# A tuned attention-and-FFN block kernel on one core: the first load split, the last FFN layer in pieces of 256, 128 and 128 tokens, and a new order of work on four engines

## The chip, the cores and the metric

One core of a Trainium2 chip runs the whole kernel. The metric is the device time of one execution in microseconds (us). The engines are TensorE (PE), VectorE (DVE), ScalarE (ACT), GpSimd (POOL) and SyncE (SP), which issues most of the DMA transfers.

## The reference, cut to what matters

```python
x = data                                  # (2, 1024, 128): 2048 tokens of 128
x = x + LN(attn(LN(x)))                   # batches of 256 tokens
x = x + LN(ffn(LN(x)))

def attn(data):
    normed = data * rsqrt(max(sum(data * data), 1e-12))
    sim = einsum('bnd,bmd->bnm', normed, normed)
    counter = softplus(sum(relu(sim)) @ W1 + b1)
    return concat([data, counter]) @ W2
def ffn(x):                               # weights of -1, 0, 1 and a scale per column
    h = silu(x @ w1.T * s1) * (x @ w2.T * s2)     # 128 -> 512
    h = gelu(h @ h1.T * sh1)                      # 512 -> 512
    h = gelu(h @ h2.T * sh2)                      # 512 -> 512
    return h @ w3.T * s3                          # 512 -> 128
```

The attention's batch axis is 2 here: each row sums the ReLU of its products with the 1024 tokens of its batch.

## The kernel before, in words

The 2048 tokens are four groups g of 512 (GT = 4 tiles of 128), two groups to a batch b. Every float value that goes into a product is split into a float16 high half and a float16 low half, so that a product is two or three float16 matmuls that add up in PSUM.

Stages, for the whole kernel, in the names of the program:

- ln0(g) and n_rows(g): statistics of x[:, g], the scaled rows (group 0 on ScalarE, 1 on VectorE, 2 and 3 on POOL), n_transpose on TensorE, then n_high (ScalarE) and n_low (VectorE).
- similarity(b, [i]) computes tile i's 128 rows against all 1024 of its batch into one of two pairs of PSUM banks, and relu_sums(b, [i]) on ScalarE sums their ReLU. The "first ReLU sum" is relu_sums(0, [0]).
- counter(g), then the softplus of the group: z_size, softplus_exp, z_positive, softplus_ln on ScalarE (exp and log need a table load of their own), softplus_sum, softplus_hi, softplus_low on VectorE. attn_data(g) and attn_counter(g) are the two products with W2; scale_data(g) on VectorE stands between them. attn_moments, residual and moments2 are the two layer norms and the first residual; rstd_pow on POOL computes the inverse roots, and shift(g) there what norm2(g) on ScalarE needs (groups 2 and 3).
- a_transpose, a_high, a_low, and the FFN: up(g, [m]) into ps_up, silu on ScalarE, gate on VectorE, up_hi on ScalarE, gate_low on VectorE; hidden(layer, g, [m]) for two layers of four blocks m, each into one of two PSUM banks (ps_two) in turn. gelu(layer, g, [m]) on ScalarE writes a float16 high half (line 513) and then the float value (line 517) from the same bank, and hid_low on VectorE makes the low half (line 1073). hidden's next turn in that bank waits for line 517. down(g) is the last product, ffn_out, ffn_moments and result the last layer norm and residual, and SP stores the result.
- weights_high, weights_scaled, weights_low and weights_rest prepare the weights. The low halves of the weights (weights_low) are read only in the general branch (`ffn(True)`), which these ternary weights don't take.

Each engine's program is a list written out by hand: near line 520 for ScalarE, 837 and 914 for TensorE, 1217 for VectorE, 369 for POOL. Nothing reorders it at run time, so a step that waits holds up all behind it on its engine. The last group's second FFN layer runs in two halves h of 256 tokens:

```python
halves = (0, 1) if layer == 1 and g == G - 1 else (None,)
```

At its end ScalarE loads the table of the square root and computes both halves' roots (last_root), and VectorE takes the reciprocal (result).

Of the kernel before, what the change touches and what calls it, by code (L numbers as in the profile page):

```python
# [22 lines left out]
ACT = mybir.ActivationFunctionType  # L23
# [6 lines left out]
P = 128  # L30
# [11 lines left out]
def build(nc, data, identity, cols, attn_w, up_w, h1_w, h2_w, w3_w, s3_row, out):  # L42
# [21 lines left out]
    with ExitStack() as ctx:  # L64
# [36 lines left out]
        root3 = sb("root3", [P, GT])  # L101
# [26 lines left out]
        sink = sb("sink", [P, 2 * G * M + M])  # L128
# [9 lines left out]
        x_in = [sem(f"x_in{g}") for g in range(G)]  # L138
        ident_in, cols_in, aw_in, s3_in, up_in, h1_in, h2_in, w3_in = (
# [63 lines left out]
        hid_lo_ready = sem("hid_lo_ready")  # L203
        down_ready = sem("down_ready")
# [23 lines left out]
        def half_cols(h):  # L228

            return slice(0, GW) if h is None else slice(h * GW // 2, (h + 1) * GW // 2)  # L230

        def tiles(h):

            return range(GT) if h is None else range(h * GT // 2, (h + 1) * GT // 2)

        turns = []
        last_downs = []
        for b in range(B):
            last = (b + 1) * BG - 1
            for layer in range(2):  # L240
                for g in range(b * BG, last + 1):
                    halves = (0, 1) if layer == 1 and g == G - 1 else (None,)
                    for h in halves:
                        for m in range(M):
                            if layer == 1 and g == last and m == 2:
                                if b == B - 1:
                                    last_downs.append(("down", last, 0) if h == 1 else ("down", last - 1, None))
# [3 lines left out]
            (turns if b < B - 1 else last_downs).append(("down", last, None if b < B - 1 else 1))  # L251
# [44 lines left out]
        def _(sync):  # L296
            sync.dma_start(x[:, 0], x_dram[0]).then_inc(x_in[0], 16)
# [21 lines left out]
            sync.wait_ge(out_stored, 16 * (BG + 2 * (G - BG)))  # L319
# [3 lines left out]
        def _(pool):  # L323
# [14 lines left out]
            def rstd_pow(n, g):  # L338

                pool.wait_ge(base_ready[n], g + 1)  # L340
                nc.gpsimd.tensor_tensor(rstd[:, n - 1, g], base[:, n - 1, g], neg_half[:, 0:GT],  # L341
# [29 lines left out]
            pool.wait_ge(pool_step, step(nc.gpsimd.memset(neg_half[:], -0.5)))  # L371
            n_rows(2)
            n_rows(3)
            row_length(0)
            row_length(1)
# [7 lines left out]
            rstd_pow(1, 3)  # L383
            rstd_pow(2, 2)
            shift(2)
            rstd_pow(2, 3)
# [3 lines left out]
            rstd_pow(3, 2)  # L390

# [1005 lines left out]
```

## Time and profile before

| | |
|---|---|
| median of 3 runs | 136.36 us (136.33 to 136.47) |
| the profiled execution's own time | 136.29 us |
| its span in the trace | 134.5 us |
| busy: TensorE, VectorE, ScalarE, POOL | 119.1, 118.3, 107.8, 21.4 us |
| granted TensorE clock, mean of the span | 0.984 of full speed |

The time of an execution holds 1.8 us more than its span. Busy shares are averages over stages with different limits, so the rows further on are read by stage. Durations of neighbouring instructions on one engine overlap by about 0.1 us, so what a step costs on a full engine is the distance from its start to the next one's.

### The profile page before, as it was taken

The numbers are of one execution on the slowest core, as the hardware profiler recorded it, in microseconds if no ns is written. First come the engines' busy times: TensorE is split into PE (matmuls) and PEld (weight loads), VectorE is DVE, ScalarE is ACT, GpSimd is POOL, SyncE is SP. The second block draws the span as 40 slices with busy tenths as digits, with TensorE's granted clock in tenths as the row PEclk, the third lists the DMA queues.
The fourth block names the chain that finished last, engine by engine and source line by source line (L and its number), as shares of the span: only waits on it lengthen the run. The fifth ranks groups of instructions, "written<-read, shape, count | busy, mean of one in ns | idle before, by whom it ended". The sixth has DMA issues, their size and how long they took to land.

```text
span 134.5 us, 2389 instructions
## 1 busy us (share of the span) xinstructions
PE 119.1 (89%) x741; PEld 63.1 (47%) x741; DVE 118.3 (88%) x383; ACT 107.8 (80%) x190; POOL 21.4 (16%) x40
## 2 busy tenths in 40 slices
PE   6999899997996789799999999999999999999700
PEld 2343364752653325454434448447444444778500
DVE  0889999989999999899999999899897999488780
ACT  3357999999999999998789779897688777747810
POOL 2000392004232000040270050000000250021000
PEclk9999999999999999999999999999999999999985
DMA  4899500000000000000000000000000002202001
GB/s 146 256 284 399 168 0 0 5 0 2 0 0 0 0 5 0 2 0 0 5 0 0 0 0 5 0 0 0 0 5 5 0 0 78 78 5 78 0 28 59
DMA packets 3757, 5.43 MB, mean 40 GB/s; under 512 B 416, under 2 KB 1824, under 8 KB 3744
## 3 DMA queue, kind: packets, MB, share of 16 engines
q1 hardware_dynamic: 3744, 5.25, 11.7%
q8 instruction: 8, 0.13, 0.4%
q14 instruction: 5, 0.04, 0.1%
HBM read 4.20 MB, written 1.05 MB: 39 GB/s over the span
## 4 chain that ended last, share of the span: by engine, by line
PE 47%; ACT 34%; DVE 9%; issue 7%; POOL 0%; DVEq 0%; ACTq 0%; POOLq 0%
PE ps_two L745 15%; PE ps_two L748 15%; ACT relu_sink L424 9%; PE ps_row L908 5%; ACT ho_hi L502 3%; ACT silu_f L490 3%; PE ps_up L745 3%; PE ps_up L748 3%; ACT gelu_f L517 2%; ACT z_abs L460 2%; DVE stats L966 2%; ACT z_pos L466 1%; ACT he_hi L513 1%; ACT z_abs L472 1%; PE ps_two L818 1%
## 5 line engine op out<-in xcount | busy, mean ns | idle before, releaser
L341 POOL TENSOR_TENSOR rstd<-base,neg_half 128x4 f32<-128x4 f32 x11 | 13.7, 1247 | 85.0 <-DVE base L976 85.0
L745 PE MATMUL ps_two<-he_hi,w_hi 128*128 128x512 f16 (+1 forms) x80 | 25.4, 336 | 0.6
L748 PE MATMUL ps_two<-he_lo,w_his 128*128 128x512 f16 (+1 forms) x80 | 25.4, 336 | 0.0
L748 PE MATMUL ps_two<-ho_lo,w_his 128*128 128x512 f16 x64 | 24.3, 379 | 0.0
L745 PE MATMUL ps_two<-ho_hi,w_hi 128*128 128x512 f16 x64 | 24.3, 379 | 0.0
L517 ACT ACTIVATE gelu_f<-ps_two,colk 128x512 f32<-128x512 f32 (+1 forms) x36 | 22.9, 636 | 0.0
L513 ACT ACTIVATE ho_hi<-ps_two,colk 128x512 f16<-128x512 f32 (+1 forms) x20 | 12.0, 600 | 6.3 <-PE ps_two L748 6.2
L424 ACT ACTIVATE relu_sink<-ps_up 128x1024 f32<-128x1024 f32 x16 | 16.4, 1032 | 0.7 <-PE ps_up L678 0.7
L513 ACT ACTIVATE he_hi<-ps_two,colk 128x512 f16<-128x512 f32 x16 | 11.0, 690 | 5.1 <-PE ps_two L748 5.0
L745 PE MATMUL ps_up<-a_hi,w_hi 128*128 128x512 f16 x32 | 12.1, 378 | 2.6 <-DVE gate_f L1095 1.3
L676 PE MATMUL ps_up<-n_hi 128*128 128x512 f16 x32 | 12.2, 382 | 2.0 <-ACT relu_sink L424 1.5
L1073 DVE CUSTOM_DVE_ANT_0 ho_lo<-gelu_f,ho_hi 128x512 f16<-128x512 f32 (+1 forms) x20 | 11.2, 580 | 1.9 <-ACT gelu_f L517 1.9
L1095 DVE SCALAR_TENSOR_TENSOR gate_f<-ps_up,colk,silu_f 128x512 f32<-128x512 f32 x16 | 11.7, 749 | 0.6
L677 PE MATMUL ps_up<-n_lo,n_hi 128*128 128x512 f16 x32 | 12.1, 379 | 0.0
L678 PE MATMUL ps_up<-n_hi,n_lo 128*128 128x512 f16 x32 | 12.1, 379 | 0.0
L748 PE MATMUL ps_up<-a_lo,w_hi 128*128 128x512 f16 x32 | 12.1, 378 | 0.0
L1101 DVE SCALAR_TENSOR_TENSOR ho_lo<-ho_hi,gate_f 128x512 f16<-128x512 f16 x16 | 10.5, 685 | 1.5 <-ACT ho_hi L502 1.5
L745 PEld LDWEIGHTS ps_two<-he_hi,w_hi 128*128 128x128 f16 x80 | 7.8, 97 | 7.9 <-issue 1.7
L748 PEld LDWEIGHTS ps_two<-he_lo,w_his 128*128 128x128 f16 x80 | 7.8, 98 | 5.6
L1073 DVE CUSTOM_DVE_ANT_0 he_lo<-gelu_f,he_hi 128x512 f16<-128x512 f32 x16 | 10.2, 687 | 0.0
L745 PEld LDWEIGHTS ps_two<-ho_hi,w_hi 128*128 128x128 f16 x64 | 6.2, 97 | 8.4 <-issue 2.3
L966 DVE BATCH_NORM_STATS2 stats<-x 128x6 f32<-128x128 f32 x32 | 6.9, 280 | 3.4 <-DMA x<-data 3.4
(132 smaller groups left out, 248.1 us busy)
## 6 DMA issues: line engine op xcount, KB each, us to landing
wf<-h_w SPq DMA_DIRECT2D x2, 1024.0 KB, 9.4
x<-data SPq DMA_DIRECT2D x4, 256.0 KB, 3.2
wf<-up_w SPq DMA_DIRECT2D x1, 512.0 KB, 5.7
out<-x SPq DMA_DIRECT2D x2, 256.0 KB, 2.0
out<-x SPq DMA_DIRECT2D x4, 128.0 KB, 1.7
wf<-w_w SPq DMA_DIRECT2D x1, 256.0 KB, 10.7
aw<-attn_w SPq DMA_DIRECT2D x1, 128.0 KB, 3.7
ident<-identity SPq DMA_DIRECT2D x1, 64.0 KB, 3.3
```

The costliest lines, as they stand in the source:

```text
L341: nc.gpsimd.tensor_tensor(rstd[:, n - 1, g], base[:, n - 1, g], neg_half[:, 0:GT], ALU.pow).then_inc(rstd_ready[n], 1)
L424: nc.scalar.activation(relu_sink[:, n % 2], pair, ACT.Relu, accum_out=rows[:, b, i:i + 1]).then_inc(relu_done, 1)
L513: nc.scalar.activation(dst[:, g % BG, m, half_cols(h)], src, ACT.Gelu, scale=scale[:, m:m + 1]).then_inc(hid_hi_ready, 1)
L517: nc.scalar.activation(gelu_f[:, n % 4, half_cols(h)], src, ACT.Gelu, scale=scale[:, m:m + 1]).then_inc(gelu_done, 1)
L676: nc.tensor.matmul(dst, n_hi[:, r], n_hi[:, c], start=True, stop=False)
L677: nc.tensor.matmul(dst, n_hi[:, r], n_lo[:, c], start=False, stop=False)
L678: mm = nc.tensor.matmul(dst, n_lo[:, r], n_hi[:, c], start=False, stop=True)
L745: nc.tensor.matmul(dst, w_hi[:, w], hi, start=first, stop=False)
L748: return nc.tensor.matmul(dst, w_for_lo, lo, start=False, stop=last)
L1073: return nc.vector.tensor_tensor_reduce(dst, src, hi, LO_SCALE, 0.0, ALU.subtract, ALU.max, sink[:, n:n + 1])
L1095: nc.vector.scalar_tensor_tensor(out=gate_tile(n), in0=up_bank(m, 1), scalar=by, in1=silu_f[:, n % 4], op0=ALU.mult, op1=ALU.mult).then_in ...
L1101: nc.vector.scalar_tensor_tensor(out=ho_lo[:, g % BG, m], in0=ho_hi[:, g % BG, m], scalar=-LO_SCALE, in1=gate_tile(n), op0=ALU.mult, op1=A ...
```

## The change

**The first load.** x[:, 0] comes in two transfers, tiles 0 and 1 on SP's queue, tiles 2 and 3 on ScalarE's. Its statistics and scaled rows follow in two parts.

**The last group's second FFN layer** runs in pieces of 256, 128 and 128 tokens. For the second and third piece ScalarE writes only the float GELU; VectorE casts the high half from it (new line) and then makes the low half. POOL computes the inverse roots of the first two pieces with pow, ScalarE and VectorE only the third's. SP stores three pieces.

**The order** of the lists of four engines is new. Among the moves: weights_high(1) and (2) and weights_scaled(2) later on ScalarE; softplus of group 3 from ahead of gelu(0, 0, .) to behind gelu(0, 1, [2]), with attn_data(3) and attn_counter(3) behind a_transpose(2) on TensorE; a_transpose(2), up(2, [0]) and up(2, [1]) ahead of hidden(1, 0, [1]); statistics of group 1 ahead of inverse_root(0), and one warm-up matmul more ahead of the first transpose; weights_high(4) ahead of attn_moments(0), and scale_data(1) behind it, on VectorE.

```diff
+        PIECES = ((0, 2), (2, 3), (3, 4))
...
-            sync.dma_start(x[:, 0], x_dram[0]).then_inc(x_in[0], 16)
+            sync.dma_start(x[:, 0, 0:GT // 2], x_dram[0][:, 0:GT // 2]).then_inc(x_in[0], 16)
...
-                for half in range(2):
-                    sync.wait_ge(half_ready, 2 * g + half + 1)
-                    t = slice(half * GT // 2, (half + 1) * GT // 2)
+                for h, ts in enumerate(PIECES if g == G - 1 else ((0, 2), (2, 4))):
+                    sync.wait_ge(half_ready, 2 * g + h + 1)
+                    t = slice(*ts)
...
+            rstd_pow(3, 3, 0)
+            rstd_pow(3, 3, 1)
...
-                    nc.scalar.activation(dst[:, g % BG, m, half_cols(h)], src, ACT.Gelu,
-                                         scale=scale[:, m:m + 1]).then_inc(hid_hi_ready, 1)
+                    if not h:
+                        nc.scalar.activation(dst[:, g % BG, m, half_cols(h)], src, ACT.Gelu,
+                                             scale=scale[:, m:m + 1]).then_inc(hid_hi_ready, 1)
...
+            nc.scalar.dma_start(x[:, 0, GT // 2:GT], x_dram[0][:, GT // 2:GT]).then_inc(x0_rest_in, 16)
             nc.scalar.preload_act_table_set("sqrt_and_others")
...
-            z_size(3)
+            up_hi(1, 0)
             silu(1, [2])
             silu(1, [3])
-            nc.scalar.preload_act_table_set("natural_log_exp_and_others")
-            softplus_exp(3)
-            z_positive(3)
-            softplus_ln(3)
             nc.scalar.preload_act_table_set("gelu_and_others")
             gelu(0, 0, [0])
...
             gelu(0, 1, [1])
+            norm2(2)
             gelu(0, 1, [2])
+            nc.scalar.preload_act_table_set("natural_log_exp_and_others")
+            softplus_exp(3)
+            a_high(2)
+            softplus_ln(3)
+            nc.scalar.preload_act_table_set("gelu_and_others")
             gelu(0, 1, [3])
...
+                    if h:
+                        pe.wait_ge(last_hi_ready, (h - 1) * M + k + 1)
+                    else:
+                        pe.wait_ge(hid_hi_ready, hid_index(1, g, k, h) + 1)
...
                     dve.wait_ge(gelu_done, n + 1)
+                    if h:
+                        nc.vector.tensor_copy(src[:, g % BG, m, half_cols(h)],
+                                              gelu_f[:, n % 4, half_cols(h)]).then_inc(last_hi_ready, 1)
+                        dve.wait_ge(last_hi_ready, (h - 1) * M + m + 1)
                     scaled_low(dst[:, g % BG, m, half_cols(h)], gelu_f[:, n % 4, half_cols(h)], src[:, g % BG, m, half_cols(h)], n).then_inc(hid_lo_ready, 1)
```

ScalarE, from the last SiLUs of group 1 to the first GELU, before (ho_hi is up_hi, z_abs is the softplus of group 3):

```order
L502 ACTIVATE ho_hi<-gate_f 128x512
L460 ACTIVATE z_abs<-ps_row,col,colk 128x512
L490 ACTIVATE silu_f<-ps_up,colk 128x512 x2
L581 ACT_TABLE_LOAD
L472 ACTIVATE z_abs<-z_abs 128x512
L466 ACTIVATE z_pos<-ps_row,col,colk 128x512
L477 ACTIVATE z_abs<-z_abs 128x512
L585 ACT_TABLE_LOAD
L513 ACTIVATE he_hi<-ps_two,colk 128x512
```

and where the load, the exp and the log stand in the change, between gelu(0, 1, [2]) and gelu(0, 1, [3]) (nrm is norm2(2), a_hi is a_high(2)):

```order
L456 ACTIVATE nrm<-x,shift,rstd 128x128 x4
L520 ACTIVATE he_hi<-ps_two,colk 128x512
L524 ACTIVATE gelu_f<-ps_two,colk 128x512
L604 ACT_TABLE_LOAD
L478 ACTIVATE z_abs<-z_abs 128x512
L487 ACTIVATE a_hi<-ps_row 128x512
L483 ACTIVATE z_abs<-z_abs 128x512
L608 ACT_TABLE_LOAD
L520 ACTIVATE he_hi<-ps_two,colk 128x512
```

One table load stood between the last SiLU and the softplus and one behind it; now one stands behind the last SiLU, and two more around the softplus.

VectorE's end before, from the last low half on (the statistics, centring and base of the first half stand ahead of this):

```order
L1073 ISA ho_lo,sink<-gelu_f,ho_hi 128x256
L1073 ISA sink 128x1
L1118 TENSOR_TENSOR y<-ps_row,s3b 128x256
L966 BN_STATS stats<-y 128x6 x2
L969 BN_AGGR mv<-stats 128x2 x2
L976 TENSOR_SCALAR base<-mv 128x2
L1046 TENSOR_TENSOR y<-y,mv 128x256
L1135 RECIPROCAL rstd<-root 128x2
L1140 SCALAR_TENSOR_TENSOR x<-y,rstd,x 128x128 x2
```

and in the change, from the second piece's y on, all behind the last low half; the one-tile statistics to centring stand there once more, for the third piece, behind the two results, and after them come a result, the reciprocal and the last result:

```order
L1154 TENSOR_TENSOR y<-ps_row,s3b 128x128
L987 BN_STATS stats<-y 128x6 x2
L990 BN_AGGR mv<-stats 128x2 x2
L997 TENSOR_SCALAR base<-mv 128x2
L1078 TENSOR_TENSOR y<-y,mv 128x256
L1154 TENSOR_TENSOR y<-ps_row,s3b 128x128
L987 BN_STATS stats<-y 128x6
L990 BN_AGGR mv<-stats 128x2
L997 TENSOR_SCALAR base<-mv 128x1
L1078 TENSOR_TENSOR y<-y,mv 128x128
L1176 SCALAR_TENSOR_TENSOR x<-y,rstd,x 128x128 x2
```

The moments of the first piece have moved from ahead of the last low halves to behind all of them.

## Rows read from the trace of the kernel before

**Rows 1.** The page's first part: busy us (share of the span) xinstructions of each engine.

```profile
PE 119.1 (89%) x741; PEld 63.1 (47%) x741; DVE 118.3 (88%) x383; ACT 107.8 (80%) x190; POOL 21.4 (16%) x40
```

**Rows 2.** Windows: length, busy of PE, PEld, DVE, ACT, POOL, PEclk, DMA share, GB/s.

```profile
40.00:50.00 10.00, 7.37 (x42) 3.58 (x40) 9.70 (x24) 9.97 (x17) 1.01 (x1) 1.00 0.01 2
58.09:115.13 57.04, 56.77 (x316) 27.63 (x314) 53.91 (x161) 46.71 (x82) 9.37 (x10) 1.00 0.03 10
115.13:127.60 12.47, 11.61 (x129) 9.71 (x127) 9.30 (x42) 8.88 (x19) 1.38 (x1) 1.00 0.07 24
```

**Rows 3.** Timeline, start: start us, us, engine, line, op [idle before <-releaser].

```profile
3.36 0.87 DVE L966 BATCH_NORM_STATS2 stats<-x 128x6 f32<-128x128 f32 x4 [3.36 <-DMA x<-data]
...
11.80 1.02 ACT L424 ACTIVATE relu_sink<-ps_up 128x1024 f32<-128x1024 f32 x1 [0.68 <-PE ps_up L678]
```

**Rows 4.** A window while x[0] lands, columns as above.

```profile
2.50:3.00 0.50, 0.50 (x3) 0.17 (x2) 0.00 (x0) 0.00 (x0) 0.00 (x0) 1.00 1.06 406
```

**Rows 5.** Timeline, VectorE: the start of attn_moments(0).

```profile
30.33 0.89 DVE L966 BATCH_NORM_STATS2 stats<-ps_two 128x6 f32<-128x128 f32 x4 [0.19 <-PE ps_two L711]
```

**Rows 6.** Timeline, ScalarE: softplus of group 3 to the first GELU.

```profile
51.83 1.28 ACT L581 ACT_TABLE_LOAD   x1
53.12 0.63 ACT L472 ACTIVATE z_abs<-z_abs 128x512 f32<-128x512 f32 x1
...
54.96 1.28 ACT L585 ACT_TABLE_LOAD   x1
56.25 0.69 ACT L513 ACTIVATE he_hi<-ps_two,colk 128x512 f16<-128x512 f32 x1
```

**Rows 7.** Timeline: gate(0,0), hid_low(0,0,[0]), the start of hidden(1,0,[1]).

```profile
43.57 0.75 DVE L1095 SCALAR_TENSOR_TENSOR gate_f<-ps_up,colk,silu_f 128x512 f32<-128x512 f32 x1
...
58.52 0.68 DVE L1073 CUSTOM_DVE_ANT_0 he_lo<-gelu_f,he_hi 128x512 f16<-128x512 f32 x1
...
70.55 0.38 PE L745 MATMUL ps_two<-he_hi,w_hi 128*128 128x512 f16 x1
```

**Rows 8.** Timeline: turns of hidden(1,3,.) in pieces of 256 tokens.

```profile
121.61 0.27 PE L748 MATMUL ps_two<-he_lo,w_his 128*128 128x256 f16 x1
122.03 0.27 PE L745 MATMUL ps_two<-he_hi,w_hi 128*128 128x256 f16 x1
```

**Rows 9.** Timeline, VectorE: from the last low half to the end.

```profile
126.61 0.42 DVE L1073 CUSTOM_DVE_ANT_0 ho_lo<-gelu_f,ho_hi 128x256 f16<-128x256 f32 x1 [0.24 <-ACT gelu_f L517]
...
127.61 0.42 DVE L1118 TENSOR_TENSOR y<-ps_row,s3b 128x256 f32<-128x256 f32 x1 [0.57 <-PE ps_row L821]
128.07 0.49 DVE L966 BATCH_NORM_STATS2 stats<-y 128x6 f32<-128x128 f32 x2
128.47 0.30 DVE L969 BATCH_NORM_AGGREGATE mv<-stats 128x2 f32<-128x6 f32 x2
128.81 0.17 DVE L976 TENSOR_SCALAR base<-mv 128x2 f32<-128x2 f32 x1
128.88 0.42 DVE L1046 TENSOR_TENSOR y<-y,mv 128x256 f32<-128x256 f32 x1
...
130.14 0.61 DVE L1140 SCALAR_TENSOR_TENSOR x<-y,rstd,x 128x128 f32<-128x128 f32 x2
```

**Rows 10.** DMA, 130.7 to 132.3 (last store: us to landing), then 132.3 to 134.4.

```profile
q8 instruction: 1, 0.02, 6.0%
out<-x SPq DMA_DIRECT2D x1, 128.0 KB, 3.3
...
q1 hardware_dynamic: 9, 0.01, 2.4%
```

**Rows 11.** Groups by form: busy us, mean ns | idle before.

```profile
L1163 DVE SCALAR_TENSOR_TENSOR w_lo<-wf,w_hi 128x1024 f16<-128x1024 f32 x5 | 6.0, 1214 | 0.0
L1024 DVE CAST sp_hi<-sp 128x512 f16<-128x512 f32 x4 | 1.7, 425 | 0.1
L341 POOL TENSOR_TENSOR rstd<-base,neg_half 128x4 f32<-128x4 f32 x11 | 13.7, 1247 | 85.0 <-DVE base L976 85.0
```

More of the change, by code:

```diff
@@ L241, in build @@
                 for g in range(b * BG, last + 1):
-                    halves = (0, 1) if layer == 1 and g == G - 1 else (None,)
-                    for h in halves:
+                    pieces = range(len(PIECES)) if layer == 1 and g == G - 1 else (None,)
+                    for h in pieces:
                         for m in range(M):
@@ L844, in ffn @@
                 up(0, general, [3])
-                counter(3)
+                attn_counter(2)
                 up(1, general, [0])
                 up(1, general, [1])
+                counter(3)
                 up(1, general, [2])
@@ L860, in ffn @@
                 hidden(0, 1, general, [3])
+                a_transpose(2)
+                attn_data(3)
                 hidden(1, 0, general, [0])
+                up(2, general, [0])
+                up(2, general, [1])
+                attn_counter(3)
                 hidden(1, 0, general, [1])
-                a_transpose(2)
                 hidden(1, 0, general, [2])
@@ L977, in moments_plus, with ln0_stats @@
                                         ALU.add).then_inc(base_ready[n], 1)
+            stats_step = {}
+            def ln0_stats(g):
+                dve.wait_ge(x_in[g], 16)
+                for t in range(GT):
+                    if g == 0 and t == GT // 2:
+                        dve.wait_ge(x0_rest_in, 16)
+                    stats_step[g] = step(nc.vector.bn_stats(stats[:, 0, g % 2, t], x[:, g, t]))
             def ln0(g):
-                dve.wait_ge(x_in[g], 16)
-                moments(0, g, x[:, g])
+                for t in range(GT):
+                    dve.wait_ge(vec_step, stats_step[g] - (GT - 1) + t)
+                    e = step(nc.vector.bn_aggr(mv[:, 0, g, t], stats[:, 0, g % 2, t]))
+                dve.wait_ge(vec_step, e)
                 var = mv[:, 0, g, :, 1]
@@ L1271, in _ @@
             gate(1, 1)
+            attn_moments(2)
             gate_low(0, 2)
             gate_low(0, 3)
-            scale_data(2)
-            weights_low(2)
+            gate_low(1, 0)
             gate(1, 2)
             gate(1, 3)
-            softplus_sum(3)
-            softplus_hi(3)
-            scale_data(3)
-            softplus_low(3)
-            attn_moments(2)
-            hid_low(0, 0, [0])
-            hid_low(0, 0, [1])
-            gate_low(1, 0)
+            residual(2)
+            weights_low(1)
+            weights_low(2)
             gate_low(1, 1)
@@ L1288, in _ @@
             gate_low(1, 3)
+            hid_low(0, 0, [0])
+            moments2(2)
+            weights_high(5)
+            hid_low(0, 0, [1])
             hid_low(0, 0, [2])
             hid_low(0, 0, [3])
-            residual(2)
-            attn_moments(3)
-            moments2(2)
-            weights_high(4)
+            weights_low(3)
             hid_low(0, 1, [0])
+            weights_low(4)
             hid_low(0, 1, [1])
+            scale_data(3)
+            a_low(2)
+            softplus_sum(3)
+            softplus_hi(3)
+            softplus_low(3)
             hid_low(0, 1, [2])
             hid_low(0, 1, [3])
-            weights_high(5)
-            weights_low(3)
-            weights_low(4)
-            weights_low(5)
+            attn_moments(3)
+            gate(2, 0)
+            residual(3)
+            moments2(3)
             hid_low(1, 0, [0])
-            residual(3)
-            a_low(2)
-            moments2(3)
+            gate(2, 1)
             hid_low(1, 0, [1])
@@ L1340, in _ @@
             result(0)
-            hid_low(0, 3, [1])
+            result(1)
             hid_low(0, 3, [2])
```

222 lines of the change are left out of this document (119 added, 103 removed).

## The prediction, made before the change was run

> **What bounds the kernel now.** I read the busy line first: TensorE 119.1 of 134.5 us, VectorE 118.3, ScalarE 107.8 [rows 1]. No engine has much air, so I read the windows by stage [rows 2]. From 40 to 50 us ScalarE and VectorE are full (9.97 and 9.70 of 10) while TensorE works 7.37 of 10: the two set the pace, with activations and elementwise work. From 58.09 to 115.13 TensorE is busy for 56.77 of 57.04 us: it sets the pace alone. From 115.13 to 127.60, the last group's second FFN layer, TensorE stalls again, and from there to 134.5 it has nothing to do: VectorE's last layer norm and the last store are the end. So the change can gain at the start, in the stalls before 58 us, and in the tail. In the dense stage nothing is gained, only handed on.
>
> **The start.** The statistics of x[0] start at 3.36, when it has landed, the first ReLU sum at 11.80 [rows 3]. The change loads the first half on SP's queue and the second on ScalarE's. While x[0] lands the DMA engines are full (share 1.06) [rows 4], and 256 KB at 406 GB/s take 0.65 us, so the first half comes 0 (the two interleave) to 0.3 us earlier. The second transfer is issued ahead of ScalarE's first table load, which nobody waits for until 5 us. ln0_stats(1), 0.8 us, now stands ahead of inverse_root(0), which costs group 0 about 0.5, but ln0(1) is ready earlier, and one more warm-up matmul stands ahead of the first transpose (0.2). Group 1's n_lo, which the first sum waits for, comes 0 to 0.6 us earlier; I take 0.4.
>
> **The middle: two ledgers.** A step's price here is the distance from its start to the next one's on a full engine, which is its duration less about 0.08 of overlap. VectorE: ahead of attn_moments(0) the change takes out weights_low(1) (1.13, a row of 1.21 [rows 11]) and scale_data(1) (0.6) and puts in weights_high(4) (1.2). With the start and two short waits gone it is there at about 29.0, against 30.33 [rows 5]. But it waits there for attn_counter(0), and TensorE, after the first sum of batch 1 ends near 24.95, still has the flag and attn_data(0) (1.5), counter(1) (0.5), a sum (1.3), attn_data(1) (1.3) and attn_counter(0) itself (0.8): 30.35. The lead is gone, and both scale_data(1) and scale_data(2) now come between there and gate(0,0): 1.2 us, so gate(0,0) moves from 43.57 [rows 7] to about 44.9. ScalarE: weights_high(2) (0.95) leaves the ReLU phase, yet counter(1) makes z_size(1) wait 0.7 and the late a_transpose and sums eat the rest; the first SiLU starts near 43.4 instead of 42.78, and silu(0,2) waits for gate(0,0).
>
> The largest piece of the middle is the softplus of group 3. Before, it lies ahead of the first GELU: z_size 0.66, a table load from 51.83, exp, ReLU and log from 53.12 to 54.96 (1.84), then the GELU's own load [rows 6]. The change moves it behind gelu(0,1,2), and moves up_hi(1,0) (0.53) ahead: 0.66 + 1.31 + 1.84 - 0.53 = 3.28 us less ahead of the first GELU, which with the lags above starts near 55.05 instead of 56.25. It is not free behind: there are two loads instead of one, so ScalarE has 1.31 us more in all. VectorE reaches hid_low(0,0,0) late: from gate(0,0) on, four gate_low(1,.) (2.4), residual(2) (1.16) and weights_low(1) (1.13) have come ahead of it and softplus(3) with its scaling (2.3) and scale_data(2) (0.6) have gone: +1.8 on top of +1.3, from 58.52 [rows 7] to about 61.5. hidden(0,1,0) waits for gate_low(1,3) and ends near 61.45 instead of 63.28, while attn_data(3) and attn_counter(3) (1.3 of TensorE) are still to come: a lead of 0.5.
>
> Then ScalarE from 55.05: eight GELU pairs 9.2, three up_hi 1.6, z_size and ReLU 1.3, norm2(2) 1.56 with 0.4 of waiting for POOL's shift, two loads 2.6, exp, log and a_hi(2) 1.7: gelu(0,1,3) ends at 73.5, a_hi(2) at 70.5. TensorE has run out at 69.95, waits 1.3 for a_lo(2), and starts hidden(1,0,1) at 73.65. Before, it started at 70.55 [rows 7], without a_transpose(2) (0.5) and up(2,0), up(2,1) (1.73), which the change puts ahead: like for like 72.8. So the middle comes out 0.85 late. A dozen hand-overs on this path are each rounded up by 0.02 to 0.05; I take half, **+0.4 us**, with bounds -2.0 and +1.2. From there gate, gate_low and hid_low stay ahead of TensorE by the same ledger, so it is passed on whole.
>
> On the table loads: the row shows 51.83 + 1.28 = 53.11 and the exp at 53.12 (the page's chain has the same), so a load costs 1.28 and nothing behind it [rows 6]. The Trainium skill, "ScalarE: Activation LUTs", What ACT_TABLE_LOAD costs, adds a drain of 1.38 to each switch; by it the extra load would cost 2.66, and the sum would be about 139.2. The trace does not bear it out.
>
> **The tail,** counted at an equal start of hidden(1,3,0,.). ScalarE: before, each turn of 256 tokens has a high half and a float GELU, and TensorE's next turn but one waits for the second (122.03, after 121.61) [rows 8]. In the change the turns after the first four have 128 tokens, 0.44 of TensorE each, one GELU of about 0.36. hidden(1,3,1,1) waits for the last pair of the first piece (0.7), the others 0.1 to 0.2, so the last GELU ends near 127.0 against 126.6: +0.4. VectorE gets eight casts and four more low halves: a cast of 128 tokens lies between 0.17 (an operation of two columns [rows 9]) and 0.43 (a cast of 512 [rows 11]); a quarter of the way up gives 0.24. A low half is 0.29, on the line through 0.42 for 256 and 0.68 for 512 [rows 7, 9]. They fit in, about 0.47 a pair, until the last: it issues its end at 127.55. Then comes the list that the last of the order listings above shows, all on VectorE. From the spacing of the 256-token rows [rows 9]: y 0.21; statistics of two tiles 0.40, aggregates 0.34, base 0.08, centring 0.34; y 0.21; one tile 0.31 + 0.19 + 0.08 + 0.21 = 0.79; two results 0.53; 0.79 again; a result 0.27; reciprocal and result 0.54. Together 4.5: the end at 132.05, against 130.14 + 0.61 = 130.75, where moments(3,0) were done before the last product: **+1.3**. POOL's pow takes 1.01 to 1.40 for four columns, 1.25 on average [rows 11], and is not known for two and one: 0 to 0.5 of waiting, I take 0.2. The last store carries 64 KB instead of 128. One of its DMA engines serves an instruction packet first, nine packets of the store come behind it, after 132.3, and the store lands after 3.3 us [rows 10]; they took some 0.8 us, and half of them saves 0.4. Tail: +1.3 + 0.2 - 0.4 = **+1.1**, bounds -0.3 and +1.8.
>
> **The sum.** 136.29 (this profiled execution: span 134.5 and 1.8 around it) + 0.4 + 1.1 = 137.8. The median of the runs is 136.36, so the difference of 0.07 does not matter.
>
> **The rivals.**
> The middle pays for the tail (faster): if VectorE is not held at attn_moments(0), because TensorE reaches attn_counter(0) by 29, and ScalarE keeps the 3.28 us, the first GELU starts at or before 53.0 and the 2.6 us that TensorE idles between 40 and 50 shrink. Then the middle is worth up to -2.0, and the time is 136.3 - 2.0 + 1.1 = 135.4. It decides where the lead at the first turn of hidden(1,3,.) passes 1.1 us. For it: the idle TensorE of 40 to 50 [rows 2]. Against it: VectorE, full in the same rows, gets more work ahead, not less. 22%.
> The store lands like the others: if no instruction packet meets the last store, it lands in 1.7 instead of 2.9, and the time is 137.8 - 1.2 = 136.6. 13%.
> More waits: pow 0.5 late, the middle at its upper bound: 136.3 + 1.2 + 1.4 = 138.9. 13%.
> The drain behind each table load: 139.2 by one more of 1.4 us ahead of a_hi(2). In rows it would be a gap behind L581's load, and there is none. 2%.
> My forecast keeps 50%.
>
> **The numbers.** A measurement of this kernel can tell about 0.2%, 0.27 us, from no change. Faster by more: the first rival and a little of the second, 0.25. Within it: most of the second, 0.11. Slower: 0.64. The likeliest case's own range is 137.0 to 138.5. To hold eight in ten it must reach both first rivals: 135.2 to 139.0.
>
> **What would show it.** Right: VectorE idle over 1 us ahead of attn_moments(0); first GELU near 55; a TensorE gap near 70 ahead of up(2,0); after the last low half an unbroken VectorE list of about 4.5 us, against 3.1 from the last y now. Wrong: hidden(1,3,0,.) starting before 114.0, or VectorE's list under 3.7 us because its parts ran while it waited for the last GELUs, or a last store that lands in under 2 us.

## The result and the profile after

The changed kernel takes 136.74 us in the median of 20 runs (136.39 to 137.46), the kernel before, run beside it, 136.56 (134.52 to 137.60). The ratio on record is 1.0054, with a 95% interval of 1.003 to 1.0079: slower by 0.54%, some 0.7 us.

That ratio takes only the fast executions, those within 1.5% of the fastest of their kernel, and by one execution of before at 134.52 us this limit falls at 136.54, with eleven of its twenty above it. Over all twenty of each, the medians are 0.18 us apart and the means 0.30 (136.82 and 136.53), which is about two standard errors (0.33). The kernel before also ran 45 times beside the experiments, without counting one of 431.76 us, with a mean of 136.46. So, by these comparisons, the change is slower by 0.2 to 0.7 us. The forecast was 137.8 and slower, 1.4 above the median before. The direction is as forecast, though close to the noise; the size is half at most.

The profiled execution of the change took 136.45 us, 134.7 of it span, so it stands 0.3 below its median.

The page's first part, where [rows 1] stood before:

```profile
PE 118.7 (88%) x773; PEld 62.5 (46%) x773; DVE 120.7 (90%) x401; ACT 108.4 (81%) x190; POOL 22.9 (17%) x42
```

VectorE has 2.4 us more to do than before and ScalarE 0.6: eight casts and smaller portions on the one; on the other a table load more, and eight GELUs of 128 tokens in place of eight of 256. TensorE's sum hardly changes (118.7, 119.1 before). The windows of [rows 2], cut at the same places of the program (the first turn of hidden(1,3,.) now starts at 114.44):

```profile
40.00:50.00 10.00, 7.99 (x48) 4.12 (x48) 9.82 (x25) 9.87 (x16) 1.01 (x1) 1.00 0.01 2
58.09:114.44 56.35, 55.08 (x323) 27.35 (x322) 52.76 (x150) 48.21 (x82) 7.25 (x9) 1.00 0.03 10
114.44:126.91 12.47, 11.72 (x159) 10.20 (x157) 10.43 (x53) 7.72 (x19) 1.38 (x1) 1.00 0.07 22
```

Between 40 and 50 us TensorE is busy for 7.99 us instead of 7.37. In the long stage it idles 1.27 us instead of 0.27. In the last turns VectorE is busy for 10.43 of 12.47 us instead of 9.30. The start and attn_moments(0), against [rows 3, 5], in the timeline:

```profile
3.25 0.87 DVE L1007 BATCH_NORM_STATS2 stats<-x 128x6 f32<-128x128 f32 x4 [3.25 <-DMA x<-data]
...
11.42 1.02 ACT L430 ACTIVATE relu_sink<-ps_up 128x1024 f32<-128x1024 f32 x1 [0.29 <-PE ps_up L691]
...
29.11 0.89 DVE L987 BATCH_NORM_STATS2 stats<-ps_two 128x6 f32<-128x128 f32 x4 [0.24 <-PE ps_two L724]
```

The first ReLU sum is 0.38 us earlier, as forecast (0.4). Single profiles scatter here: over all runs of this case it starts between 11.35 and 11.67 in the ten kernels with the change's start and the split load, and between 11.80 and 11.96 in the three with the start of before. attn_moments(0) starts at 29.11 after a wait of 0.24, where I had forecast 30.35 after a wait of over 1 us. Its releaser, TensorE, in the timeline of the same stretch (lines 721 to 724 are the products of attn_data and attn_counter, 712 is counter, 689 starts a sum of ReLUs):

```profile
25.12 0.23 PE L721 MATMUL ps_two<-aw_hi,n_hi 128*128 128x128 f16 x1
...
25.75 0.22 PE L724 MATMUL ps_two<-aw_hi,n_lo 128*128 128x128 f16 x1
25.81 0.62 PE L712 MATMUL ps_row<-ident,rows 128*128 128x128 f32 x4
26.27 0.38 PE L689 MATMUL ps_up<-n_hi 128*128 128x512 f16 x1
...
27.57 0.22 PE L721 MATMUL ps_two<-aw_hi,n_hi 128*128 128x128 f16 x1
...
28.24 0.22 PE L721 MATMUL ps_two<-aw_hi,sp_hi 128*128 128x128 f16 x1
```

attn_data(0) takes from 25.12 to 25.81: 12 products, 0.69 us. attn_data(1) takes from 27.57 to 28.24: 0.67. From the softplus of group 3 to the first GELU, against [rows 6], on ScalarE:

```profile
52.35 1.28 ACT L590 ACT_TABLE_LOAD   x1
53.65 0.69 ACT L520 ACTIVATE he_hi<-ps_two,colk 128x512 f16<-128x512 f32 x1
...
66.37 1.28 ACT L604 ACT_TABLE_LOAD   x1
67.67 0.63 ACT L478 ACTIVATE z_abs<-z_abs 128x512 f32<-128x512 f32 x1
68.20 0.58 ACT L487 ACTIVATE a_hi<-ps_row 128x512 f16<-128x512 f32 x1
68.68 0.62 ACT L483 ACTIVATE z_abs<-z_abs 128x512 f32<-128x512 f32 x1
69.31 1.28 ACT L608 ACT_TABLE_LOAD   x1
70.61 0.69 ACT L520 ACTIVATE he_hi<-ps_two,colk 128x512 f16<-128x512 f32 x1
```

The first GELU starts 2.6 us earlier. Each load is followed by the next operation 1.30 us after its start, so a switch costs the 1.28 of its row. And the rows that answer to [rows 7] (gate(0,0), hid_low(0,0,[0]), and on TensorE the first product that needs a_lo(2), then hidden(1,0,[1])):

```profile
43.22 1.41 DVE L1127 SCALAR_TENSOR_TENSOR gate_f<-ps_up,colk,silu_f 128x512 f32<-128x512 f32 x2
...
59.60 0.68 DVE L1105 CUSTOM_DVE_ANT_0 he_lo<-gelu_f,he_hi 128x512 f16<-128x512 f32 x1
...
69.76 0.38 PE L758 MATMUL ps_up<-a_hi,w_hi 128*128 128x512 f16 x1 [1.27 <-DVE a_lo L1110]
...
72.15 0.38 PE L758 MATMUL ps_two<-he_hi,w_hi 128*128 128x512 f16 x1
```

The forecast wait of TensorE for a_lo(2) is there (1.27, forecast 1.3), but everything stands 1.3 to 1.5 us earlier than forecast. Like for like, hidden(1,0,[1]) leads by 0.65 us (72.8 before, 72.15 now), and hidden(1,3,0,.) by 0.69. VectorE's tail, against [rows 9], from the last pairs of cast and low half on:

```profile
126.03 0.22 DVE L1143 CAST ho_hi<-gelu_f 128x128 f16<-128x128 f32 x1
126.28 0.29 DVE L1105 CUSTOM_DVE_ANT_0 ho_lo<-gelu_f,ho_hi 128x128 f16<-128x128 f32 x1
...
126.80 0.29 DVE L1105 CUSTOM_DVE_ANT_0 ho_lo<-gelu_f,ho_hi 128x128 f16<-128x128 f32 x1
...
127.01 0.29 DVE L1154 TENSOR_TENSOR y<-ps_row,s3b 128x128 f32<-128x128 f32 x1
127.22 0.48 DVE L987 BATCH_NORM_STATS2 stats<-y 128x6 f32<-128x128 f32 x2
...
129.36 0.61 DVE L1176 SCALAR_TENSOR_TENSOR x<-y,rstd,x 128x128 f32<-128x128 f32 x2
...
130.86 0.35 DVE L1176 SCALAR_TENSOR_TENSOR x<-y,rstd,x 128x128 f32<-128x128 f32 x1
```

After the last low half comes an unbroken list, 127.01 to 131.67: 4.66 us, forecast 4.5. Counted from the first turn of hidden(1,3,.), VectorE ends after 17.23 us, against 15.62 before: +1.61. Behind VectorE's end the span has 3.03 us left, against 3.75: -0.7. So by the two profiles the part ahead of the tail gave 0.7 us and the tail cost 0.9. The -0.7 is the least certain of these: the same tail leaves 2.8 to 3.7 us in other runs (table under run 10).

### The profile page after: what moved, and what is told of

It is laid out like the page before. It is cut to its first block, busy times and chain, and to the rows that moved or that the text cites. A ratio compares the mean times of both kernels' runs of the same rounds, so it can differ in the third digit from the quotient of the medians.

```text
span 134.7 us, 2498 instructions
## 1 busy us (share of the span) xinstructions
PE 118.7 (88%) x773; PEld 62.5 (46%) x773; DVE 120.7 (90%) x401; ACT 108.4 (81%) x190; POOL 22.9 (17%) x42
## 4 chain that ended last, share of the span: by engine, by line
PE 50%; ACT 29%; DVE 9%; issue 8%; DMA 2%; ACTq 0%
PE ps_two L758 15%; PE ps_two L761 14%; ACT relu_sink L430 4%; ACT gelu_f L524 4%; PE ps_up L758 3%; ACT ho_hi L508 3%; PE ps_up L761 3%; ACT he_hi L520 3%; ACT silu_f L496 3%; PE ps_up L689 3%; PE ps_up L691 2%; PE ps_up L690 2%; ACT z_pos L472 2%; DMA x<-data 2%; ACT z_abs L466 1%
## 5 line engine op out<-in xcount | busy, mean ns | idle before, releaser
L345 POOL TENSOR_TENSOR rstd<-base,neg_half 128x4 f32<-128x4 f32 (+2 forms) x13 | 14.4, 1111 | 92.0 <-DVE base L997 92.0
L758 PE MATMUL ps_two<-he_hi,w_hi 128*128 128x512 f16 (+2 forms) x96 | 26.1, 308 | 0.7 <-ACT gelu_f L524 0.4
L761 PE MATMUL ps_two<-he_lo,w_his 128*128 128x512 f16 (+2 forms) x96 | 26.0, 308 | 0.0
L524 ACT ACTIVATE gelu_f<-ps_two,colk 128x512 f32<-128x512 f32 (+2 forms) x40 | 23.9, 600 | 2.5 <-PE ps_two L761 2.1
L520 ACT ACTIVATE ho_hi<-ps_two,colk 128x512 f16<-128x512 f32 (+1 forms) x16 | 10.1, 633 | 5.6 <-PE ps_two L761 5.6
L1105 DVE CUSTOM_DVE_ANT_0 ho_lo<-gelu_f,ho_hi 128x512 f16<-128x512 f32 (+2 forms) x24 | 11.9, 512 | 1.2 <-ACT gelu_f L524 0.8
L758 PEld LDWEIGHTS ps_two<-he_hi,w_hi 128*128 128x128 f16 x96 | 9.3, 97 | 7.6 <-issue 2.2
L761 PEld LDWEIGHTS ps_two<-he_lo,w_his 128*128 128x128 f16 x96 | 9.4, 98 | 5.3
L508 ACT ACTIVATE ho_hi<-gate_f 128x512 f16<-128x512 f32 x16 | 9.7, 632 | 1.1 <-PE ps_two L837 1.1
```

The lines of the kernel that those rows point to most:

```text
L345: nc.gpsimd.tensor_tensor(rstd[:, n - 1, g, t], base[:, n - 1, g, t], neg_half[:, t], ALU.pow).then_inc(rstd_ready[n], 1)
L508: nc.scalar.activation(ho_hi[:, g % BG, m], gate_tile(n), ACT.Copy, scale=1.0 / LO_SCALE).then_inc(up_hi_ready, 1)
L520: nc.scalar.activation(dst[:, g % BG, m, half_cols(h)], src, ACT.Gelu, scale=scale[:, m:m + 1]).then_inc(hid_hi_ready, 1)
L524: nc.scalar.activation(gelu_f[:, n % 4, half_cols(h)], src, ACT.Gelu, scale=scale[:, m:m + 1]).then_inc(gelu_done, 1)
L758: nc.tensor.matmul(dst, w_hi[:, w], hi, start=first, stop=False)
L761: return nc.tensor.matmul(dst, w_for_lo, lo, start=False, stop=last)
```

## The experiments

Before each run stood what each theory expects. Theory A: the tail costs, everything ahead of it gains.

**1. The change's tail alone,** on the kernel before: the hunks with PIECES, the cast, pow for two pieces and the last lists, and nothing else.

> The kernel before with the change's tail alone: pieces of 256, 128 and 128 tokens, high halves of the last two cast by VectorE, the new lists of the last turns. Theory A (the tail costs, everything ahead of it gains): VectorE's end counted from the first turn of hidden(1,3,.) is 16.9 to 17.3 us against 15.6, the last store gives back 0.5 to 0.8, so the time is 0.6 to 1.2 us longer than before. Theory B (the tail costs nothing and the order of the middle costs): within 0.3 us of before. Theory C (only the landing of the last store matters): faster than before by 0.4 to 0.8.

Measured: 137.58 us against 136.41, ratio 1.0087 (1.0057 to 1.0117). +1.2 us: theory A, not B or C.

**2. Everything but the tail:** the changed kernel with two halves of 256 tokens as before.

```diff
-        PIECES = ((0, 2), (2, 3), (3, 4))
...
-            hid_low(1, 3, [0], 2)
-            hid_low(1, 3, [1], 2)
             ffn_out(3, 0)
+            ffn_moments(3, 0)
```

> The changed kernel with the tail of before: two halves of 256 tokens, high halves by ScalarE, moments(3,0) ahead of the last low halves, stores of 128 KB. All that the change does ahead of hidden(1,3,.) stays. Theory A: the lead of 0.69 us at hidden(1,3,0,.) comes out whole, 135.4 to 136.0 us, faster than before by 0.4 to 0.8. Theory B: 0.3 us or more slower than before. If it is within 0.2 us of before, the lead is absorbed by a wait in the tail, and that wait is to be named.

Measured: 135.85 us, ratio 0.9961 (0.9943 to 0.9978). -0.5 us. The two ratios of runs 1 and 2 multiply to 1.0048, with an interval of about 1.001 to 1.008. The whole change measures 1.0054 by the ratio on record and 1.0022 by the means of all executions, and both lie in it: within the noise the two parts account for the whole. The profiled execution of this run took 136.48, 0.6 above its median and the slowest of its twelve; in it the first turn of hidden(1,3,.) starts at 114.75, so that 0.38 us of the lead of 0.69 are there. It had 0.21 us less already at the first ReLU sum (11.63).

**3. The moments of the first piece ahead of the last low halves.** This tests why the tail costs.

```diff
-            ffn_out(3, 0)
             hid_low(1, 3, [2], 2)
...
+            ffn_out(3, 0)
+            ffn_moments(3, 0)
             hid_low(1, 3, [0], 2)
```

> The changed kernel with down(3,0) four turns earlier on TensorE (ahead of the first turn of the third piece), and on VectorE ffn_out(3,0) and ffn_moments(3,0) (1.35 us) ahead of the low halves of the third piece instead of behind them. If what costs is the place of the moments at the end of the list (Theory A as I put it in the prediction), the list behind the last low half falls from 4.66 to about 3.3 us and the time by 0.5 to 1.2 us. If what costs is that VectorE is full from 120 us to the end (Theory A2: its work counts, not its order), the last low half comes later by as much, and the time is within 0.3 us of the changed kernel.

Measured: 137.31 us, ratio 1.0067 (1.0039 to 1.0094). By the ratios this is not told apart from the change, by the medians it is 0.6 us above it; in no case is it faster. The list behind the last low half is shorter, but that low half comes later. From the timelines of VectorE and ScalarE:

```profile
126.09 0.22 DVE L1143 CAST ho_hi<-gelu_f 128x128 f16<-128x128 f32 x1
...
127.76 0.29 DVE L1105 CUSTOM_DVE_ANT_0 ho_lo<-gelu_f,ho_hi 128x128 f16<-128x128 f32 x1
...
131.49 0.35 DVE L1176 SCALAR_TENSOR_TENSOR x<-y,rstd,x 128x128 f32<-128x128 f32 x1
...
126.27 0.37 ACT L524 ACTIVATE gelu_f<-ps_two,colk 128x128 f32<-128x128 f32 x1
```

The last low half stands 0.96 us later than in the change (0.78 counted from the first turn, 114.62 here), and the end is 17.22 us behind the first turn, against 17.23. The last GELU had ended at 126.64, so VectorE began its last low half 1.12 us behind it, where the change has 0.30. What counts is VectorE's sum of work, not the place of the moments. The 0.6 us between the medians lie behind VectorE's end: the span has 3.7 us left there, against 3.0.

**4. High halves by ScalarE again,** in the small pieces.

```diff
-                    if not h:
-                        nc.scalar.activation(dst[:, g % BG, m, half_cols(h)], src, ACT.Gelu,
...
+                    nc.scalar.activation(dst[:, g % BG, m, half_cols(h)], src, ACT.Gelu,
...
-                    if h:
-                        nc.vector.tensor_copy(src[:, g % BG, m, half_cols(h)],
...
```

> The changed kernel with ScalarE making the high halves of the second and third piece again (a second GELU of 128 tokens, about 0.37 us each, eight of them) and without VectorE's eight casts (0.25 us each, 2.0 us). If VectorE's sum of work bounds the tail (A2): faster by up to 1 us, less what ScalarE's 8 x 0.37 = 3 us of GELU add where TensorE waits for it. If ScalarE then sets the pace (0.74 us per turn against 0.47), the last GELU ends 1.5 to 2.5 us later than 126.50 and the kernel is 0.5 to 1.5 us slower. I expect the second, by 0.5 us.

Measured: 137.72 us, ratio 1.009 (1.0063 to 1.0117). The last GELU ends 12.91 us behind the first turn instead of 12.06, later by 0.85 where 1.5 to 2.5 was expected, and VectorE waits for it between low halves:

```profile
124.30 0.29 DVE L1101 CUSTOM_DVE_ANT_0 ho_lo<-gelu_f,ho_hi 128x128 f16<-128x128 f32 x1 [0.60 <-ACT gelu_f L523]
```

So the casts are no mistake once the pieces are small: without them it is not faster, and slower by 0.5 us by the ratios (the intervals overlap) and by 1.0 by the medians.

**5. attn_data computed twice** for groups 0 and 1: my price as a fact. The step of the prediction that had failed was by now plain, and this tests whether the rest of that ledger stands.

```diff
+                if g < BG:
+                    row_product(row_bank(g), n_hi[:, c], n_lo[:, c], slice(0, D), True)
                 row_product(row_bank(g), n_hi[:, c], n_lo[:, c], slice(0, D), True).then_inc(pa_ready, 1)
```

> The changed kernel with attn_data(0) and attn_data(1) each computed twice by TensorE, 24 products of 0.056 us instead of 12: the 1.3 us each that my prediction took for one of them, where the trace of the change shows 0.65. If this price is the step that failed, the rest of my ledger holds from here: attn_counter(0) ends near 30.4 instead of 29.07, VectorE waits over 1 us ahead of attn_moments(0), the first turn of hidden(1,3,.) starts 0.5 to 1.2 us later than 114.44, and the time is 137.2 to 137.9. If the middle has slack of its own between 29 and 66 us, the delay is absorbed and the time stays within 0.3 us of the changed kernel.

Measured: 138.50 us, ratio 1.0137 (1.0108 to 1.0167): above the change by 1.1 us by the ratios and by 1.8 by the medians, and above the 137.2 to 137.9 that was expected. The timeline of VectorE and ScalarE:

```profile
30.43 0.89 DVE L989 BATCH_NORM_STATS2 stats<-ps_two 128x6 f32<-128x128 f32 x4 [1.25 <-PE ps_two L724]
...
54.97 0.69 ACT L520 ACTIVATE he_hi<-ps_two,colk 128x512 f16<-128x512 f32 x1
```

| | forecast | this run | the change |
|---|---|---|---|
| attn_moments(0) | 30.35 | 30.43 | 29.11 |
| gate(0,0) | 44.9 | 44.54 | 43.22 |
| first GELU | 55.05 | 54.97 | 53.65 |
| hid_low(0,0,[0]) | 61.5 | 60.92 | 59.60 |
| hidden(1,0,[1]) | 73.65 | 73.47 | 72.15 |
| hidden(1,3,0,.) | 115.5 | 115.76 | 114.44 |

Every mark moves by 1.32 us, what the 24 added products take (24 x 0.056), from 29 to 115 us: this stretch has no slack. VectorE's end moves by as much (17.22 us from the first turn). With the wrong price made true, four of the six marks come out within 0.3 us, the others within 0.6.

**6. Two halves, with the cast:** the kernel of run 2, the second half's high halves by VectorE.

```diff
+                    if not h:
+                        nc.scalar.activation(dst[:, g % BG, m, half_cols(h)], src, ACT.Gelu,
...
+                    if h:
+                        nc.vector.tensor_copy(src[:, g % BG, m, half_cols(h)],
+                                              gelu_f[:, n % 4, half_cols(h)]).then_inc(last_hi_ready, 1)
...
```

> The changed kernel with the last group in two halves of 256 tokens as before and moments(3,0) in the old place, but the second half's high halves cast by VectorE instead of a second GELU by ScalarE: the cast without the small pieces. A cast of 256 tokens should take about 0.29 us, four of them 1.2 us of VectorE, against 4 x 0.50 us of GELU. If the small pieces are what costs (more instructions for the same tokens) this is as fast as the version with the old tail or faster by up to 0.5 us (last GELU earlier). If the casts cost, it lies 0.3 to 0.9 us above it.

Measured: 136.84 us, ratio 1.0034 (1.0015 to 1.0052), 0.0073 or 1.0 us above run 2. In the timeline the last two pairs stand so:

```profile
125.65 0.29 DVE L1131 CAST ho_hi<-gelu_f 128x256 f16<-128x256 f32 x1
125.97 0.43 DVE L1093 CUSTOM_DVE_ANT_0 ho_lo<-gelu_f,ho_hi 128x256 f16<-128x256 f32 x1
...
126.65 0.43 DVE L1093 CUSTOM_DVE_ANT_0 ho_lo<-gelu_f,ho_hi 128x256 f16<-128x256 f32 x1
```

The last GELU ends at 125.59, 0.37 us earlier from the first turn than in run 2, but the last low half starts 1.06 us behind it, because VectorE now has a pair of 0.67 for each turn. Counted from the first turn, VectorE's end is 16.29 us instead of 15.63. The casts cost even without small pieces. The pieces put VectorE's end 0.94 us later still (17.23), but by the times they cost little or nothing beside the casts: the change's median is 136.74, this run's 136.84. By the profiles the last store gives back 0.7 us of it.

**7. The old tail with an early result(3,0).** Run 2's profile had VectorE idle 0.57 us ahead of the last y, with the first half's inverse root waiting for the table load at the very end.

```diff
+            rstd_pow(3, 3, 0)
...
-            last_root(0)
...
+            result(3, 0)
             ffn_out(3, 1)
             ffn_moments(3, 1)
-            result(3, 0)
```

> The changed kernel with the old tail, but the first half's inverse root by POOL's pow (0.80 us for two columns) as in the change, and result(3,0) on VectorE ahead of ffn_out(3,1), where VectorE idled 0.57 us. VectorE's last list loses a reciprocal and two results, 0.72 us; up to 0.2 of it comes back where the results are longer than the idle time. Expected 0.4 to 0.7 us faster than the version with the old tail alone, 135.2 to 135.6, unless the last store's landing sets the end whatever VectorE does: then within 0.2 of it.

Measured: 133.33 us, ratio 0.977 (0.9743 to 0.9797): 2.5 us under run 2, where 0.4 to 0.7 was expected, and faster than both kernels. VectorE's part is what was expected: 14.93 us from the first turn instead of 15.63. The rest is behind it: the span ends 2.1 us after VectorE instead of 4.2. Runs 9 and 10 are about that.

**8. The softplus of group 3 back** ahead of the first GELU, in the changed kernel.

```diff
+            z_size(3)
             silu(1, [2])
             silu(1, [3])
+            nc.scalar.preload_act_table_set("natural_log_exp_and_others")
+            softplus_exp(3)
+            z_positive(3)
+            softplus_ln(3)
             nc.scalar.preload_act_table_set("gelu_and_others")
...
-            z_size(3)
...
-            z_positive(3)
...
-            nc.scalar.preload_act_table_set("natural_log_exp_and_others")
-            softplus_exp(3)
             a_high(2)
-            softplus_ln(3)
-            nc.scalar.preload_act_table_set("gelu_and_others")
```

> The changed kernel with z_size(3), the table load, exp, ReLU and log of group 3 back ahead of the first GELU and a_hi(2) ahead of gelu(0,1,3), with one table load less. If moving the softplus is what gave the lead at hidden(1,3,0,.): first GELU near 56.6 instead of 53.65, and 0.3 to 1.2 us slower than the changed kernel. If it gave nothing (the second load and the wait of 1.2 us for a_lo(2) ate it): within 0.3 us. If it cost: faster by more than 0.3 us.

Measured: 141.14 us, ratio 1.0289 (1.0234 to 1.0345). Far more than expected. The first GELU starts at 57.67, 4.0 later, and the waits of the stretch from 50 to 62 show TensorE standing for it:

```profile
PE ps_two L757 <- ACT gelu_f L524: 3.9, 1, 3.9
```

The first turn of hidden(1,3,.) starts at 119.23, 4.8 later. The kernel before has its softplus there and is not so slow, since its other lists are laid out for it (TensorE has attn_data(3) and attn_counter(2) and (3) to do among the turns of hidden(0,0,.)). That is my reading and was not tried by itself. What the run shows is that in the order of the change the move is needed, not that it is worth 4 us alone.

**9. The early result(3,0) in the kernel before,** the same edit as in run 7.

> The kernel before with one edit in the tail: the first half's inverse root by POOL's pow and result(3,0) ahead of ffn_out(3,1), so that its store is issued 2.5 us ahead of the last one instead of 0.7. If what that edit gave to the changed kernel with the old tail (2.5 us) is a thing of the tail alone, it gives the same here: 133.7 to 134.2 us. If only VectorE's shorter list counts, it gives 0.5 to 0.9 us: 135.6 to 136.0.

Measured: 134.04 us, ratio 0.982 (0.9793 to 0.9847). -2.5 us: the gain belongs to the tail alone. Runs 7 and 9 have the same tail and differ only ahead of it, and 0.7 us lie between their medians: the lead of the middle once more.

**10. The first half's store held back.** Run 7, but SP waits for both halves.

```diff
-                    sync.wait_ge(half_ready, 2 * g + half + 1)
+                    sync.wait_ge(half_ready, 2 * g + half + 1 if g < G - 1 else 2 * G)
```

> The version with the old tail and the early result(3,0), but SP holds the first half's store back until the second half is ready too: the last two stores of 128 KB are issued back to back at about 129.3 us, VectorE's list untouched. If the last store lands late because the one ahead of it is still on the DMA engines (4.2 us against 2.1), the landing goes back to about 4 us and the time to 135.0 to 135.6. If the landing only depends on when an instruction packet comes, it stays within 0.4 us of 133.3.

Measured: 136.10 us, ratio 0.9966 (0.9943 to 0.999): 2.7 us are given back, more than expected, with VectorE's list the same (14.93 us). The DMA view of each run, over the stretch after its last store is issued (run 7 from 129.2 to 131.4; this run from 130.5 to 134; busy tenths and GB/s in 40 slices):

```profile
DMA  0101010000000000049999966100000000000000
GB/s 0 19 0 19 0 37 0 0 0 0 0 0 0 0 0 0 0 149 335 372 335 354 391 205 205 38 0 0 0 0 0 0 0 0 0 0 0 0 0 0
```

```profile
DMA  6999548997300000000000000000000000000000
GB/s 222 374 351 316 176 129 293 339 515 269 94 0 0 0 0 0 0 0 0 0 0 0 0 0 12 12 0 12 12 12 12 12 12 0 0 0 0 0 0 0
...
q8 instruction: 1, 0.02, 2.5%
```

The first view has the last store alone, the second both. Their bodies move at some 150 to 500 GB/s, and a few packets come behind a body at a trickle, 12 to 37 GB/s. In this run the trickle, from 132.6 to 133.4, is the last thing and sets the end. In run 7 it belongs to the first half's store, comes before the last store moves, and nobody waits for it. [rows 10] show the same trickle in the kernel before.

| kernel | VectorE's end from the first turn | span left behind it |
|---|---|---|
| before | 15.62 | 3.75 |
| the change | 17.23 | 3.03 |
| 1, new tail alone | 17.00 | 3.2 |
| 2, old tail | 15.63 | 4.2 |
| 3, moments early | 17.22 | 3.7 |
| 4, ScalarE's high halves | 17.64 | 3.4 |
| 5, attn_data twice | 17.22 | 3.7 |
| 6, two halves, cast | 16.29 | 3.7 |
| 7, early result | 14.93 | 2.1 |
| 8, softplus back | 17.18 | 3.0 |
| 9, early result, before | 14.93 | 2.1 |
| 10, store held back | 14.93 | 4.6 |
| 11, one load | 17.23 | 2.8 |
| 12, a_high(2) early | 14.93 | 2.3 |

The change and runs 5, 8 and 11 have the same tail and leave 3.0, 3.7, 3.0 and 2.8 us, so differences under 1 us in the last column are not shown by one profile each. How the last store comes late is not the same either. In the change SP's instruction that issues it takes 1.35 us, where those of the two stores ahead of it take 0.33. Below are its row, the DMA view of 131.6 to 134.7, and then the row of run 3:

```profile
131.70 1.35 SPq L321 DMA_DIRECT2D out<-x  x1
...
DMA  0200005983000000100000000499400000000000
GB/s 0 106 0 0 0 0 152 271 245 106 20 0 0 7 7 7 13 0 7 13 0 0 0 0 0 139 291 271 132 13 0 0 0 0 0 0 0 0 0 0
...
131.87 0.35 SPq L321 DMA_DIRECT2D out<-x  x1
```

The body of the store before it moves near 132.2 and its trickle ends near 133.1. The issue of the last store ends at 133.05, and its 64 KB move at 133.5 to 133.9, with nothing behind them. It is the same in runs 1, 4, 8 and 11 (the issue takes 1.1 to 1.7 us, 2.8 to 3.4 are left); in runs 3 and 5 it takes 0.35 and 0.51 and 3.7 are left. As I read it, in the change the last store pays for the trickle of the store ahead of it; no run tests that, and what makes an issue long or short is not known.

**11. x[0] in one transfer,** in the changed kernel.

> The changed kernel with x[0] loaded in one transfer on SP's queue. The trace gives the split load 0.11 us (statistics from 3.25 instead of 3.36), my prediction 0 to 0.3 before the rest of the start. Expected: first ReLU sum 0.0 to 0.3 us later than 11.42, time within 0.3 us of the changed kernel. If the first ReLU sum comes 0.38 later or more, the split is the whole of the start's gain.

Measured: 136.77 us, ratio 1.001 (0.9984 to 1.0036), against 136.74 and 1.0054: no worse than the change. The statistics start at 3.19 (3.25 with two transfers), the first ReLU sum at 11.42 in both. The split load is worth nothing that shows beside the scatter of 0.3 us. What is left for the 0.38 us of the start is the order, with two n_lo back to back and the statistics of group 1 early; that was not tried by itself.

**12. a_high(2) ahead of the table load,** on run 7's kernel.

```diff
+            a_high(2)
             nc.scalar.preload_act_table_set("natural_log_exp_and_others")
             softplus_exp(3)
-            a_high(2)
```

> The version with the old tail and the early result(3,0), with a_high(2) ahead of the table load and the exp of group 3 instead of behind them. It takes away the 1.2 us that TensorE waits for a_lo(2) near 69. If that wait is on the path: up to 1.2 us faster, 132.1 to 132.6. If the next step, hidden(1,0,1), then waits for gelu(0,1,3) instead, whose end does not move (71.87, against its start at 72.15): 0 to 0.3 us faster. I expect the second.

Measured: 133.71 us, ratio 0.9786 (0.976 to 0.9812), not told apart from run 7 (its median is 0.4 us higher, where up to 0.3 lower was expected). The waits from 64 to 73 us show why it gains nothing:

```profile
PEld ps_row L713 <- DVE sp_hi L1040: 1.0, 1, 1.0
...
PE ps_up L750 <- DVE a_lo L1094: 0.5, 1, 0.5
```

The wait for a_lo(2) falls from 1.27 to 0.5 us, and a new one of 1.0 us for sp_hi(3) stands ahead of attn_counter(3): the softplus is now late by what a_hi(2) gained. I had named the wait for gelu(0,1,3) as the next; it was this one.

## Why the prediction was right, and where it was not

The forecast held in direction and in its wide range of 135.2 to 139.0, though the time lies below the 137.0 to 138.5 of its likeliest case, and its two parts did not hold alike: the tail costs what it said, and the middle, forecast as a loss, is a gain. The sum stayed on the slow side because the tail costs more than the middle gives. Of the four signs named for it, two came (the wait of TensorE near 70, the list of 4.5 us) and two did not (VectorE idle over 1 us at attn_moments(0), first GELU near 55).

**The tail** was forecast at +1.1 us; by the new tail alone it measures 1.0087 or +1.2, by the two profiles +0.9. VectorE's end was to come 1.3 us later from the first turn and comes 1.61 later. The terms: the last GELU +0.4 (measured +0.6 from the first turn); the list of 4.5 us (4.66); a cast of 0.24 (0.22) and a pair of 0.47 (0.47 to 0.50); the wait for pow 0.2 (none: 0.80 us for two columns and 0.55 for one were done in time); the smaller last store -0.4 (-0.7 by one profile, none to 1.0 in the runs with the same tail). These errors nearly cancel: +0.3 at VectorE's end, -0.2 for pow, -0.3 for the store. The -0.4 stood on the late packets behind the last store becoming half as many; in the change there are none behind it, and it moves after those of the store ahead of it, so this term has its sign by luck. That one DMA engine serves an instruction packet first, no view here shows. The other sizes hold, but the reason that the list gave, the moments that moved behind the last low halves, does not: run 3 moves them back and gains nothing. From 120 us on VectorE has no idle stretch over 0.4 us, and it is its work that grew (run 6: the casts alone put its end 0.66 us later).

**The middle** was forecast at +0.4 us and came out at -0.5 (run 2) to -0.7 (the profiles). The step that failed is one price: "attn_data(0) (1.5) ... attn_data(1) (1.3)". Twelve products take 0.67 us; I had counted two groups of twelve as one. With it fell "The lead is gone": attn_counter(0) ends at 29.07, and VectorE's 1.2 us at attn_moments(0) remained. Run 5 shows that this price made nearly all of the difference: with 24 products the marks of the ledger come true, down to the wait of 1.25 us and the first GELU at 54.97. On **"I take half"** it decides nothing: the lag at hidden(1,3,0,.) was then 0.63 us, midway between the 0.85 of the ledger and the 0.4 of the halving.

**The start** came at its forecast 0.4. The split load, for which I had 0 to 0.3, shows no part in it.

**The rivals.** The middle pays: two of its conditions came half true (attn_counter(0) by 29; the first GELU at 53.65, asked for was 53.0), and the lead at the turn was 0.69 us, under the 1.1 that it needed. The drain behind each table load: the Trainium skill, "ScalarE: Activation LUTs", What ACT_TABLE_LOAD costs, adds 1.38 us of drain to a load of 1.28. The rows at 52.35, 66.37 and 69.31 above are each followed by the next operation after 1.30 us, so no drain shows here. More waits: the wait for pow did not come. The store that lands like the others: not in this kernel (2.6 us from issue), but runs 7, 9 and 10 show that there is such a case and what decides it.

## What to carry to other kernels

Count the instructions of one call in the program's text before pricing it by a row of the trace; where an engine has no slack, an error of 0.6 to 0.8 us per call passes undiminished to the end, and moving work inside a full engine's list (run 3) changes nothing. A tail is judged by the sum of the fullest engine's work and by what stands behind its end: look at how far apart the last two stores are issued, since here 2.5 us between them in place of 0.7 was worth more than every reordering of the middle.

## What the runs showed of the hardware

- The last store. With the two last stores of 128 KB issued 0.7 us apart or closer, the span ends 3.7 to 4.6 us after VectorE; with 2.5 us between them, 2.1 to 2.3. The bodies of the stores move in well under 1 us in both; what differs is which store has the few late packets. With three last stores, the last two of 64 KB and 0.46 us apart, it is 2.8 to 3.7. The Trainium skill, "DMA: Bandwidth & Descriptors", Anatomy of one DMA — SWDGE (gpsimd) path, gives a DMA that GpSimd issues a fixed cost of about 2.0 us beside the moving of its bytes. The stores here are issued by SP, and they do not follow it: some land in 1.7 us with their moving included, below the 2.0, and the last store of the kernel before in 3.3 [rows 10]. An instruction packet (q8) is listed in the same stretches, but that it makes the trickle was not tried, and stays open.
- VectorE's cast from float to half takes 0.22 us for 128 tokens, 0.29 for 256 and 0.43 for 512, so about 0.15 us of each is fixed; a low half takes 0.29, 0.42 and 0.68. Halving a piece of 256 thus costs 0.15 us per operation.
- POOL's pow takes 0.55 us for one column, 0.80 for two and 1.19 for four in the mean (the change).
- A table load is 1.28 us in every place read between 40 and 76 us, with the next operation 1.29 to 1.30 us after its start where that one had nothing else to wait for.
